# Products of probabilities and values in adjacent pairs, in a causal attention stage

**Trace summary.** The page is one execution under the profiler, slowest core; times in us unless marked ns, Lnnn a source line. Parts: engine busy times, 40 slices in busy tenths (PEclk is TensorE's granted clock), DMA queues, the critical chain, the costliest instruction groups (busy, mean ns, idle before and its releaser), DMA issues.

```text
span 1386.7 us, 19573 instructions
## 1 busy us (share of the span) xinstructions
PE 1342.3 (97%) x7017; PEld 871.9 (63%) x7017; DVE 755.1 (54%) x1954; ACT 523.8 (38%) x992; POOL 287.3 (21%) x315
## 2 busy tenths in 40 slices
PE   4999999999999989999999999999899999999999
PEld 3788888888887643333333333334588888888887
DVE  5443534434356679888899989993532232322212
ACT  3322322122112135677777777776211111111111
POOL 1111142133134111333222112111011121111111
PEclk9999999999999989999999999999999999999999
DMA  5212104244014310443324352535770020200100
GB/s 178 91 38 72 61 23 118 87 188 141 1 48 118 61 38 13 68 70 52 52 53 70 49 153 47 72 102 166 208 263 0 0 91 1 83 9 0 61 1 30
DMA packets 95649, 103.28 MB, mean 74 GB/s; under 512 B 50641, under 2 KB 58833, under 8 KB 94785
## 3 DMA queue, kind: packets, MB, share of 16 engines
q1 hardware_dynamic: 92112, 101.68, 27.7%
q10 hardware_dynamic: 3440, 0.36, 0.2%
HBM read 67.08 MB, written 34.41 MB: 73 GB/s over the span
## 4 chain that ended last, share of the span: by engine, by line
PE 89%; DVE 4%; issue 2%; DMA 2%; ACT 1%; SPq 1%; ACTq 1%; POOLq 0%; DVEq 0%; POOL 0%
PE psum L1828 17%; PE psum L1180 17%; PE psum L1712 10%; PE psum L809 9%; PE psum L1156 9%; PE psum L1802 9%; PE psum L1691 8%; PE psum L463 4%; PE psum L1431 2%; PE psum L340 1%; DVE masked_scores L830 1%; PE psum L475 1%; PE psum L254 1%; DVE rowmax L824 1%; DMA recip_sb<-recips 1%
## 5 line engine op out<-in xcount | busy, mean ns | idle before, releaser
L1861 ACT ACTIVATE probs<-psum 128x512 f32<-128x512 f32 (+1 forms) x608 | 312.1, 582 | 127.9 <-PE psum L1691 125.7
L830 DVE CUSTOM_DVE_ANT_0 masked_scores<-psum,mask 128x128 bf16<-128x128 f32 (+3 forms) x512 | 233.3, 485 | 35.8 <-PE psum L809 32.4
L809 PE MATMUL psum<-k_stack,q_stack 96*128 96x512 bf16 (+3 forms) x768 | 233.9, 332 | 7.4 <-DVE rowmax L830 3.6
L1691 PE MATMUL psum<-q_stack,k_stack 98*128 98x512 bf16 (+1 forms) x608 | 220.4, 373 | 0.3 <-ACT probs L1861 0.3
L824 DVE TENSOR_REDUCE rowmax<-psum 128x1 f32<-128x512 f32 x256 | 176.1, 688 | 13.7 <-PE psum L809 10.3
L1712 PE MATMUL psum<-probs,v_ones 128*32 128x512 f32 (+3 forms) x1536 | 164.3, 500 | 0.4 <-POOL probs L1645 0.4
L809 PEld LDWEIGHTS psum<-k_stack,q_stack 96*128 96x128 bf16 x768 | 73.6, 98 | 128.8 <-DVE rowmax L830 37.0
L1645 POOL TENSOR_SCALAR_AFFINE_SELECT probs<-probs 128x512 f32<-128x512 f32 x128 | 82.1, 641 | 331.0 <-ACT probs L1861 306.3
L2033 DVE SCALAR_TENSOR_TENSOR ffn_hid<-ffn_hid,psum 128x512 f32<-128x512 f32 (+1 forms) x44 | 30.3, 688 | 187.6 <-ACT ffn_hid L1895 187.6
L1651 POOL TENSOR_TENSOR ffn_hidL<-ffn_hid,ffn_hidH 128x512 fp32r<-128x512 f32 (+1 forms) x44 | 56.9, 1293 | 343.6 <-ACT ffn_hidH L1901 343.6
L1691 PEld LDWEIGHTS psum<-q_stack,k_stack 98*128 98x128 bf16 x608 | 57.6, 98 | 98.7 <-ACT probs L1861 68.1
(11 more groups left out here) (157 smaller groups left out, 2576.6 us busy)
## 6 DMA issues: line engine op xcount, KB each, us to landing
q_stack<-q_parts SPq DMA_DIRECT2D x90, 128.0 KB, 4.5
q_parts<-parts SPq DMA_DIRECT2D x48, 128.0 KB, 1.8
ffn_x<-L_attn_x SPq DMA_DIRECT2D x4, 1024.0 KB, 6.1
ffn_res<-L_attn_x SPq DMA_DIRECT2D x4, 1024.0 KB, 7.9
x<-ffn_res SPq DMA_DIRECT2D x16, 256.0 KB, 2.1
context<-ctx_out SPq DMA_DIRECT2D x64, 64.0 KB, 2.5
o_res<-x SPq DMA_DIRECT2D x4, 1024.0 KB, 7.3
ctx_sb<-context SPq DMA_DIRECT2D x16, 256.0 KB, 7.4
```

Source lines behind the costliest of these rows:

```text
L809: self.nc.tensor.matmul(self.psum[:, bank, self.columns(g, n)], self.q[g % SLOTS][0:SROWS, hh, P * qt:P * qt + P], self.k[g % SLOTS][0:SRO ...
L830: self.nc.vector.tensor_tensor_reduce(out=self.unused[:, n % plan.SRING, 0:keys], in0=scores, in1=self.mask[:, BANK - keys:BANK], scale=1. ...
L1691: nc.tensor.matmul(st_tile(g, n), k[slot][0:MROWS, P * kt:P * kt + P], q[slot][0:MROWS, hh:hh + together, q0:q0 + w], start=True, stop=Tru ...
L1861: nc.scalar.activation(probs_tile(g, u)[:, hh:hh + together, 0:units[u][2]], st_tile(g, a), ACT.Exp, scale=DH ** -0.5).then_inc(st_free, 1)
```

**Timings so far.**

| what | before |
|---|---|
| median of 3 runs | 1387.06 us (1386.12 to 1387.14) |
| the profiled execution | 1388.67 us, span 1386.7 us |
| granted TensorE clock, mean | 0.993 |
| PE busy | 1342.3 us (97%) |
| DVE busy | 755.1 us (54%) |
| ACT busy | 523.8 us (38%) |
| POOL busy | 287.3 us (21%) |
| score products, L1691, PE | x608, 220.4 us |
| maxima products, L809, PE | x768, 233.9 us |
| weigh products, L1712, PE | x1536, 164.3 us |
| exponentials, L1861, ACT | x608, 312.1 us |

**Task.**

```python
x = x + 0.5 * ffn(layernorm(x))
q, k, v = x_norm @ Wq.T, x_norm @ Wk.T, x_norm @ Wv.T      # x_norm = layernorm(x); q, k rotated
scores = einsum('bhgtd,bhkd->bhgtk', qg, k) / sqrt(DH)
scores = where(causal, scores, finfo(float32).min)
attn = softmax(scores, axis=-1)
ctx = einsum('bhgtk,bhkd->bhgtd', attn, v)
x = x + ctx.reshape(b, t, E) @ Wo.T
x = x + 0.5 * ffn(layernorm(x))
```

**Modification.** Of the units 0 and 1, 2 and 3, up to 10 and 11, the first takes the place of the second in the order, so that the two weigh items stand next to each other. All else keeps its place.

```diff
@@ class Plan
     WO_AT = 10
+    WITH_NEXT = (0, 2, 4, 6, 8, 10)
     CC = E // P
@@ def order(self, g)
         for u, (kt, q0, _) in enumerate(self.units):
             at = sum(exps[:self.filled[u] + 1]) / sum(exps) + (masked_lag if q0 == P * kt else plain_lag)
             weighed.append(max(at, weighed[-1] if weighed else 0))
-            items.append((weighed[u] % 1, ("weigh", -int(weighed[u]), u)))
+        for u in self.WITH_NEXT:
+            weighed[u] = weighed[u + 1]
+        for u, at in enumerate(weighed):
+            items.append((at % 1, ("weigh", -int(at), u)))
```

**Estimate beforehand.** The prediction took TensorE to bound the attention stage. From 1387 us it took off 23 us for fewer switches and added 11 us for waits, giving 1375 us, range 1362 to 1390 us, with a 0.76 chance of faster.

**After the run.** Change in run time: +0.5%.

| | before | with the pairs |
|---|---|---|
| median | 1387.14 us (5 runs, 1386.12 to 1387.22) | 1394.21 us (5 runs, 1393.04 to 1395.84) |
| profiled execution's span | 1386.7 us | 1393.8 us |
| PE busy | 1342.3 us | 1337.4 us |
| ACT busy | 523.8 us | 514.7 us |
| products with values (L1712, now L1716), PE busy | 164.3 us | 145.5 us |

The ratio is 1.005 (95% interval 1.0039 to 1.0061): the kernel is 7 us slower, though the products with the values keep TensorE busy for 19 us less.

The account below looks back on a forecast made before the run.

Parts of the forecast that it names:

- What bounds the stage: Attention stage, about 540 to 930 us: TensorE bounds it, busy 99.85 and 98.97 of 100 us, so its costs show nearly one for one.
- 9% of room: VectorE in the attention stage, busy 91.32 and 90.35 of 100 us: the idle share left before it gets in the way.
- ScalarE's ring of probability buffers: Four buffers hold probabilities; ScalarE, waiting for one to be freed, would stand one to two us, twice a group.
- The saving of 0.24 us for each of 96 switches, 23 us: Into and out of products with values: twelve switches a group become six, over 16 groups, if paired products leave no gap.
- 32 blocked places: First exponentials of tile 4 and the next group's tile 0, waiting for probability buffers: 0.3 us each, 10 us.
- 1 us on the rest: Allowance for all other costs, beside remarks that VectorE runs dry during a pair and would be over 96% busy.
- The strongest way to slower: TensorE waits 0.4 us at all 96 pairs for score bank, maxima bank or probabilities: 38 us, giving 1402 us; slower 0.14.

**Why the forecast of a faster kernel failed.**

**The main cause.** The kernel became 7.1 us slower (1387.14 to 1394.21 us), because the waits that the new order makes, some 29 us, ate more than the 22 us that fewer switches gave. Two of the costs were isolated by runs.

First, TensorE stands for the keys of the group after next: asking for them earlier, with all pairs kept, took 8.1 us off (1386.06 us), and the same edit without pairs did nothing (1387.46 us).

Second, TensorE makes its products for VectorE's row maxima in longer bursts, and VectorE, over 90% busy, can't follow through four banks. With VectorE's maxima cut to half of their scores and the keys early, the pairs gained 10.7 us (1377.13 to 1366.42 us); with full maxima and early keys they gained 1.4 us. That is 9.3 us given back. Part of it sits at one pair, that of units 8 and 9 at the group's start: in a group of the middle, leaving these two apart gives back 0.36 us, as much as halving the maxima does. This pair alone, with all others apart, made the kernel slower (1393.15 us, with no wait for keys); the five other pairs without it took 1386.54 us, though TensorE still stood 8.5 us for keys.

The remaining 11 us or so were not isolated. The sum -10.7 + 9.3 + 8.1 = +6.7 us is made of differences of the same times, so its nearness to the measured +7.1 us is no further check.

**What bounds the stage: right.** The forecast said TensorE, until VectorE with 9% of room or ScalarE's ring of probability buffers got in the way. VectorE did, and halving its maxima brought the pairs' gain from 1.4 to 10.7 us.

**The saving of 0.24 us for each of 96 switches, 23 us: right in mechanism and size.** The forecast was that the second product of a pair starts behind the first with no gap. By the starts of the instructions, the time beyond columns around the products with the values fell from 2.89 to 1.5 us in a group of the middle, 1.4 us, or about 22 us over 16 groups. The Trainium skill, TensorEngine Tiling (Array Packing), section Key Properties, says that changing the tiling mode drains TensorE, and that tiles within a mode run independently. These products use tiles of 128 x 32 between products on 128 columns, and the trace agrees that a switch costs: about 0.1 us on the way in and 0.15 us on the way out, and next to nothing between two products of a pair. That it is a drain, no run here shows.

**"I put 0.3 us on each of the 32 blocked places, 10 us, and 1 us on the rest": the step that failed.** The 11 us against the saving should have been about 29 us (22 saved, 7 slower). The forecast priced the waits that follow from the four probability buffers, and left 1 us for all else. Two terms were missing or far too small. VectorE running dry behind a pair and being over 96% busy was a remark within that 1 us, and measured 9.3 us. Keys had no term at all, and measured 8.1 us: SyncE's load of queries and keys waits on the count of products with the values, the very items that moved. In one typical group without pairs the first use of the new keys came 4.4 us after the end of the load's last issue, and with pairs, where TensorE had to stand, the keys were there 3.7 us after it: less than a microsecond of slack. The pairs start the load 1.2 us later in the group and reach its first use about 0.4 us sooner, and TensorE stood 0.8 us. With five pairs, units 8 and 9 left apart, the load was back at its old time and TensorE still stood 8.5 us for keys, because another moved product had stood between the load and its use. So it was not the late start alone.

**The clock, which had no term either.** Behind the two longest stands for keys (1.9 us) the granted clock was 0.5, the 1.2 GHz level, for 3.4 us each, which costs some 1.7 us each time; those two groups took 32.8 us and 29.6 us against 29.5 us and 26.6 us before. With the keys early no such drop was seen in these groups. This is one execution, of 1395.84 us with a mean granted clock of 0.990. Three others had 0.993, the kernel before's, and still took 1393.0 to 1394.4 us, so the drops can't be more than a part of the cause.

**The strongest way to slower had the right direction and a wrong weight.** It priced waits of 0.4 us at each of 96 pairs, 1402 us. The waits came at few places: at the first use of the new keys, once in each of eight groups, and in the long stretch around the group's start, ahead of the pair of units 8 and 9.

**What stays open.** With keys early and maxima halved, the pairs gave 10.7 us of the 22 us that the switches save. The starts show small waits at score products (0.3 us a group in the middle, 0.44 us at one more place in four groups), where ScalarE had stood for probability buffers: in the kernel with pairs and early load its list of waits puts 46.5 us on the products with the values between 600 and 930 us, and in the kernel before there is no such entry. These are 24 stands of 1.9 us on average, about two a group, as the forecast said; what they cost TensorE was not measured. That these are the other half was not isolated by a run. Nor was the kernel run that the findings point to, five pairs with units 8 and 9 apart and the keys early; from 1386.54 us less 8.5 us of stands it would take 1378 us, an estimate.

**What to carry to other kernels.**

Before moving an item in an engine's order, list every semaphore that its completion feeds, and for each waiter the slack to its first use, loads of a later stage included. A gain from batching on the bounding engine is only kept as far as the rings to its neighbours cover the burst: here VectorE was 91% busy behind four banks, and 9.3 us went there of the 10.7 us that the pairs gain with shorter maxima. Judge each batch by itself: one of the six pairs cost more than it saved. If the load's release sits on an item that need not gate it, put it on the true last reader first.

**What the runs showed of the hardware.**

In the kernel with all pairs a stand of TensorE of 1.9 us was twice followed by 3.4 us at the 1.2 GHz level, and stands of 0.5 to 1.2 us were not. The length of the stand alone does not decide it: in the kernel with pairs and early load TensorE stood 2.0 us, to 806.16 us, for the load of Wo (1.8 us in its list of waits), and the granted clock was 1.00 from 804 to 820 us.

Products on four 32-column tiles that follow each other, 16 instructions in a row, ran without a fixed cost in between: 1.64 us for 512 and 384 columns, against 1.00 and 0.78 us apart, and 1.49 us for the columns alone.
